# Convolution of a feed-forward layer: the left tap of every second block moved from ScalarE and GpSimd to VectorE, with a new order of turns

### What is the reference?

```python
def _L0_ffn_ref(x, w1, conv_w, conv_b, w2):
    ...
    h = bit_linear(x, w1)
    h = depthwise_conv1d(h.transpose(0, 2, 1), conv_w, conv_b)
    h = h.transpose(0, 2, 1)
    h = jax.nn.silu(h)
    return bit_linear(h, w2)
...
x = x + _L0_xattn_ref(_layernorm(x), ctx_1024, ...)
x = x + _L0_ffn_ref(_layernorm(x), ...)
x = x + _L1_xattn_ref(_layernorm(x), ctx_1024, ctx_1024, ...)
x = x + _L1_ffn_ref(_layernorm(x), ...)
```

### Which lines change?

For odd m, ScalarE writes only the centre tap; VectorE then adds the left tap and, one turn later, the right tap, both from the bank, and frees it; SiLU waits for the bank's release instead of GpSimd. For even m all stays, and the two `tap` tiles now serve the four even blocks of a stream by turns. The strings of turns of all five engines are new; in VectorE's the eight additional turns are included, in GpSimd's the eight that fall away are gone.

```diff
 TURNS = {
-    "sp": "01010010001010111001010001000110110011011011001010110111100",
+    "sp": "01010011000100110011010010001011001010001101101001111110011",
...
-    "pool": "0101001000000000101000000001110101100110011110101110100001000110101010001100110110101001010101010111"
-           "0111011101001110100",
+    "pool": "0101011000000000001000011001001001111010111010000100101010100100110001100101001111010101011001101111"
+           "0011010100000111111",
 }
...
-                nc.scalar.activation(st.hid[:, m, :].rearrange("p (b n) -> p b n", b=NB), h, ACT.Identity,
-                                     bias=conv_b[:, m:m + 1], scale=conv_w[:, m, 1:2])
-                if m >= 2:
-                    act.wait_ge(st.conv_ready, m - 1)
-                nc.scalar.activation(st.tap[:, m % 2, :, 1:S], h[:, :, 0:S - 1], ACT.Copy, scale=conv_w[:, m, 0:1]).then_inc(st.taps_ready, 1)
+                centre = nc.scalar.activation(st.hid[:, m, :].rearrange("p (b n) -> p b n", b=NB), h, ACT.Identity,
+                                              bias=conv_b[:, m:m + 1], scale=conv_w[:, m, 1:2])
+                if m % 2:
+                    centre.then_inc(st.taps_ready, 1)
+                    return
+                if m >= 4:
+                    act.wait_ge(st.conv_ready, m // 2 - 1)
+                nc.scalar.activation(st.tap[:, m // 2 % 2, :, 1:S], h[:, :, 0:S - 1], ACT.Copy, scale=conv_w[:, m, 0:1]).then_inc(st.taps_ready, 1)
 
             def ff_silu(st, m):
-                act.wait_ge(st.conv_ready, m + 1)
+                if m % 2:
+                    act.wait_ge(st.bank_free["B"], st.emptied("B", ("ffh", m)))
+                else:
+                    act.wait_ge(st.conv_ready, m // 2 + 1)
                 nc.scalar.activation(st.hid[:, m, :], st.hid[:, m, :], ACT.Silu).then_inc(st.s_ready, 1)
...
-            def conv_right(st, m):
+            def conv_outer(st, m):
                 b = "AB"[m % 2]
                 h = st.hid[:, m, :].rearrange("p (b n) -> p b n", b=NB)
+                psum = st.bank[b][:].rearrange("p (b n) -> p b n", b=NB)
                 dve.wait_ge(st.taps_ready, m + 1)
...
+                if m % 2:
+                    st.links.mark(nc.vector.scalar_tensor_tensor(out=h[:, :, 1:S], in0=psum[:, :, 0:S - 1], scalar=conv_w[:, m, 0:1],
+                                                                 in1=h[:, :, 1:S], op0=ALU.mult, op1=ALU.add))
+                    yield
+                    st.links.wait()
+                nc.vector.scalar_tensor_tensor(out=h[:, :, 0:S - 1], in0=psum[:, :, 1:S], scalar=conv_w[:, m, 2:3],
+                                               in1=h[:, :, 0:S - 1], op0=ALU.mult, op1=ALU.add).then_inc(st.bank_free[b], 1)
...
-                            conv_right(st, m)
+                            yield from conv_outer(st, m)
...
-                    elif what == "ffh" and s[1] < KH:
+                    elif what == "ffh" and s[1] in range(0, KH, 2):
...
-                        nc.gpsimd.tensor_tensor(h[:, :, 1:S], h[:, :, 1:S], st.tap[:, m % 2, :, 1:S], ALU.add).then_inc(st.conv_ready, 1)
+                        nc.gpsimd.tensor_tensor(h[:, :, 1:S], h[:, :, 1:S], st.tap[:, m // 2 % 2, :, 1:S], ALU.add).then_inc(st.conv_ready, 1)
```

More of the change, by code:

```diff
@@ L147 @@
-    "pool": "0101001000000000101000000001110101100110011110101110100001000110101010001100110110101001010101010111"
-           "0111011101001110100",
+    "sp": "01010011000100110011010010001011001010001101101001111110011",
+    "pe": "0010100100110010110011110000101011010010000000100111000101110001000000010110110011011011111111101100"
+           "1100000010001010001011101111111100010110000001110100000000000001000001100101000110111111101110111111"
+           "0011010111001100101110011111111011000010010110011110000011010001010110000101011000010110011010011101"
+           "0101101110001010101101110111011010011101011",
@@ new lines @@
+    "act": "0000101011011001110100010100010100101010001001011111010111000100001000100010000100111101111111111110"
+           "1000000000000010100100110010110111110010111011101011110111101001010010110001001000101110011000010010"
+           "1001011000101010010111110010101101110100110011001110111110101000000000011111111111",
+    "dve": "0001101100000001111101001001000001010000100000101100000101100011101100010000111100001110000000111100"
+           "0011110001111111000101100100000010000101000000111001000011011000110000110001111011001001011111111111"
+           "1111000111110010100110001010000000000000011011111010111011111110110011111111011000111000011110111100"
+           "0000000000001111111111111110000010011010010110000011011000111101100110101010111010111010000000000000"
+           "00000000000111111111111111111111111",
@@ L960, in layernorm_stats @@
                 nc.vector.tensor_scalar(st.var_eps[:], st.mv[:, :, 1], EPS, None, ALU.add).then_inc(st.var_ready, 1)
-            def conv_right(st, m):
+            def conv_outer(st, m):
                 b = "AB"[m % 2]
                 h = st.hid[:, m, :].rearrange("p (b n) -> p b n", b=NB)
+                psum = st.bank[b][:].rearrange("p (b n) -> p b n", b=NB)
                 dve.wait_ge(st.taps_ready, m + 1)
-                nc.vector.scalar_tensor_tensor(out=h[:, :, 0:S - 1], in0=st.bank[b][:].rearrange("p (b n) -> p b n", b=NB)[:, :, 1:S],
-                                               scalar=conv_w[:, m, 2:3], in1=h[:, :, 0:S - 1],
-                                               op0=ALU.mult, op1=ALU.add).then_inc(st.bank_free[b], 1)
+                if m % 2:
[5 more added lines that the diff above has]
+                                               in1=h[:, :, 0:S - 1], op0=ALU.mult, op1=ALU.add).then_inc(st.bank_free[b], 1)
             def magnitudes(st, m):
```

### What did one profiled run look like?

One profiled execution on the slowest core, in us unless ns is written; L12 is line 12 of the kernel. 1 busy time (PEld: TensorE's weight loads), 2 busy tenths in 40 slices (PEclk: granted clock), 3 DMA queues, 4 the chain that ended last, 5 costly groups with the idle time before them and its releaser, 6 DMA issues.

```text
span 383.4 us, 5298 instructions; the slowest of 8 cores (379.6 to 383.4 us)
## 1 busy us (share of the span) xinstructions
PE 336.2 (88%) x1924; PEld 272.7 (71%) x1924; DVE 236.9 (62%) x477; ACT 184.3 (48%) x314; POOL 192.4 (50%) x146
## 2 busy tenths in 40 slices
PE   0989999998775658597999988999999999999995
PEld 0645889976554345375588966887888888888885
DVE  2457967777978977877477765625435354265433
ACT  1543546357996423245375556344445453353520
POOL 0474358503466649318400012277678585666882
PEclk9999999999999888797899999999999999999999
DMA  7936400010700000003132200353464260753003
GB/s 155 279 88 72 114 3 0 2 16 6 152 2 0 2 0 0 2 1 58 43 124 84 48 34 5 110 143 143 148 216 147 87 216 19 256 196 110 2 0 109
DMA packets 33444, 30.58 MB, mean 80 GB/s; under 512 B 22354, under 2 KB 25452, under 8 KB 33420
## 3 DMA queue, kind: packets, MB, share of 16 engines
q1 hardware_dynamic: 31620, 27.32, 25.3%
q10 hardware_dynamic: 1800, 2.94, 2.9%
HBM read 28.51 MB, written 1.74 MB: 79 GB/s over the span
## 4 chain that ended last, share of the span: by engine, by line
PE 65%; DVE 18%; ACT 7%; DMA 4%; POOL 2%; issue 2%; ACTq 1%; DVEq 0%; SPq 0%; POOLq 0%
PE bank_A L733 11%; PE bank_B L733 10%; PE bank_D L620 8%; PE bank_C L747 6%; PE bank_D L747 6%; PE bank_A L593 4%; PE bank_C L606 4%; PE bank_B L593 4%; DVE arena L1200 3%; DVE arena L1193 3%; PE bank_B L646 2%; DMA xin<-in_x 2%; PE bank_D L574 2%; DMA arena<-comb_rows 2%; ACT xn L830 2%
## 5 line engine op out<-in xcount | busy, mean ns | idle before, releaser
L1224 DVE TENSOR_TENSOR w_lo<-raw_w,w_hi 128x768 fp32r<-128x768 f32 x34 | 45.6, 1355 | 40.8 <-ACT w_hi L894 40.8
L1347 POOL TENSOR_TENSOR u_lo<-arena,u_hi 128x512 fp32r<-128x512 f32 x34 | 46.3, 1369 | 28.2 <-ACT u_hi L923 28.2
L1341 POOL TENSOR_TENSOR arena<-arena 128x512 f32<-128x512 f32 x32 | 48.5, 1525 | 23.7 <-ACT arena L914 22.6
L1270 POOL TENSOR_TENSOR rstd<-var_eps,neg_half 128x4 f32<-128x4 f32 x8 | 8.1, 1014 | 95.8 <-DVE var_eps L960 95.8
L923 ACT ACTIVATE u_hi<-arena 128x512 fp32r<-128x512 f32 x34 | 21.4, 632 | 57.9 <-DVE arena L1248 55.6
L1248 DVE TENSOR_TENSOR arena<-arena,bank_B 128x512 f32<-128x512 f32 x34 | 23.0, 684 | 41.8 <-POOL arena L1341 35.4
L767 ACT ACTIVATE arena<-bank_C 128x512 f32<-128x512 f32 (+2 forms) x50 | 25.9, 527 | 39.7 <-PE bank_C L606 35.2
L620 PEld LDWEIGHTS bank_D<-vals,arena 128*128 128x128 f32 (+1 forms) x320 | 39.8, 195 | 4.3 <-DVE arena L1113 2.6
L620 PE MATMUL bank_D<-vals,arena 128*128 128x51 f32 (+3 forms) x320 | 40.2, 272 | 2.4 <-DVE arena L1113 2.4
L894 ACT ACTIVATE w_hi<-raw_w 128x768 fp32r<-128x768 f32 x34 | 28.1, 838 | 2.9 <-PE bank_D L747 2.8
L1327 POOL TENSOR_TENSOR arena<-arena 128x510 f32<-128x510 f32 x16 | 20.8, 1305 | 16.1 <-DVE arena L966 16.1
(11 more groups left out here) (173 smaller groups left out, 853.9 us busy)
## 6 DMA issues: line engine op xcount, KB each, us to landing
raw_w<-in_moe_w SPq DMA_DIRECT2D x34, 384.0 KB, 3.8
arena<-comb_rows SPq DMA_DIRECT2D x16, 512.0 KB, 5.6
raw_w<-in_ff_w ACTq DMA_DIRECT2D x4, 512.0 KB, 7.4
att_w<-in_att_w SPq DMA_DIRECT2D x6, 256.0 KB, 5.9
xin<-in_x SPq DMA_DIRECT2D x4, 256.0 KB, 7.6
out<-xr SPq DMA_DIRECT2D x4, 256.0 KB, 2.4
v_rows_scratch<-v_keys SPq DMA_DIRECT2D x4, 154.0 KB
v_rows<-v_rows_scratch SPq DMA_DIRECT2D x8, 72.0 KB, 4.0
```

The costliest lines, as they stand in the source:

```text
L1224: nc.vector.tensor_tensor(st.w_lo[:, n % SPLIT_SLOTS, :], st.raw[:, n % RAW_SLOTS, :], st.w_hi[:, n % SPLIT_SLOTS, :].bitcast(F32), ALU.su ...
L1341: nc.gpsimd.tensor_tensor(st.m_silu[:, n % 2, :], st.m_silu[:, n % 2, :], st.comb_b[:, c % 2, j, :], ALU.mult).then_inc(st.u_ready, 1)
L1347: nc.gpsimd.tensor_tensor(st.u_lo[:, n % 2, :], st.m_t[:, n % 2, :], st.u_hi[:, n % 2, :].bitcast(F32), ALU.subtract).then_inc(st.ulo_read ...
```

### How long did it take before?

| | before |
|---|---|
| time, median of 3 runs | 400.58 us (386.74 to 403.21) |
| profiled execution, its own time | 385.2 us |
| span of the slowest core in it | 383.4 us (cores 379.6 to 383.4) |
| granted TensorE clock, cores | 0.964 to 0.975 |
| busy: TensorE | 336.2 us (88%) |
| busy: VectorE | 236.9 us (62%) |
| busy: ScalarE | 184.3 us (48%) |
| busy: GpSimd | 192.4 us (50%) |
| chain that ended last | PE 65%, DVE 18%, ACT 7%, DMA 4%, POOL 2% |

### What happened to the run time?

Faster: a run takes 1.5% less time than it did.

| | before | after |
|---|---|---|
| time, median of 4 runs | 393.66 us (386.10 to 403.21) | 380.07 us (379.50 to 398.05) |
| ratio, 95% interval | | 0.9849 (0.9819 to 0.9880) |
| profiled execution, its own time | 385.2 us | 379.5 us |
| span of the slowest core in it | 383.4 us | 377.4 us |

The kernel became 1.5% faster, about 5.8 us of 386.4 us by that ratio. Both kernels have executions in which one die runs at a lower clock (the ones near 400 us); the ratio is taken without them. The plain means of the other executions, 386.4 and 379.9 us, lie 6.5 us apart, which the interval allows.

The account below looks back on a forecast made before the run. No single engine was taken to bound the changed part throughout: ScalarE paced 100 to 113 us, VectorE 122 to 134 us. From 386.74 us, -4 + 3 - 2.5, about -3.5 us, gave 383 us, range 376 to 398 us.

Parts of the forecast that it names:

- the term that was to bring it: New division of work in the convolution: -4 us, +3 us and -2.5 us, about -3.5 us in sum.
- The new order of turns may add or take 3 us elsewhere; I put it at nothing.: Outside the priced stretches: the engines' new order might add or take 3 us; counted as nothing.
- -4 us: Stretch with ScalarE busy (100 to 113 us): some three odd blocks' bank-to-SiLU ways, each 1.3 us shorter, lie on the path.
- +3 us: Stretch that VectorE fills (122 to 134 us): about four added VectorE passes of about 0.74 us cost 3 us.
- 2 to 2.5 us: Same VectorE-filled stretch: two or three fewer GpSimd additions shorten long VectorE writes, giving back 2 to 2.5 us.
- All eight passes fall on a VectorE that has no idle time: Rival: long writes stay long, +5.9 us, worse order 2 us more, about 394 us; no chance of its own given.

### Why was the prediction right, and where it was not?

The forecast was 383 us, 1% faster, in a range of 376 to 398 us; the median is 380.07 us and the ratio 0.9849. Direction and range hold; the gain was 5.8 us and not 3.5 us. The main cause of the measured gain is that VectorE has next to no idle time left in the convolution, 0.9 us where it was 7.5 us, so that the convolution takes 45.4 us after 50.6 us; and it takes both parts of the change for that: with the new division of work and the old order the kernel took 1.0006 of the time before (0.9982 to 1.0031), with the old division and the new order 0.9966 (0.9937 to 0.9995), with both 0.9849. That the length of the convolution counts in full is shown by the kernel with eight GpSimd additions put back: its order is that of the changed kernel, its convolution is 3.8 us longer, and it takes 4.1 us more. Besides this the convolution starts 2.0 us earlier, the second product takes 3.4 us longer, and about 2 us are won behind it. The forecast was partly lucky: the term that was put at nothing was needed for all of the gain, and the term that was to bring it brought nothing alone.

- **"The new order of turns may add or take 3 us elsewhere; I put it at nothing."** This is the step that failed. With the new division of work the order was worth 6.1 us (1.0006 to 0.9849 of 386.4 us), the whole of the gain; with the old division 1.3 us. (Seen from the other side, the division of work was worth 4.5 us with the new order and nothing with the old one.) About three quarters of the order's share, or more, came with the order up to the middle of the convolution alone (0.9886, 0.9849 to 0.9922): the first product starts earlier by some 2 us, and stream 1's input is transposed at 101 us and not at 107 us, so that stream 1's blocks come while stream 0's still run.
- **"-4 us" from the part paced by ScalarE.** The step failed too. Between 84 and 135 us the idle time of SiLU that ended with GpSimd's addition fell from 7.9 to 5.9 us, but 3.1 us that ended with VectorE's right tap came in, so that SiLU waited 9.3 us in all. With the old order the division of work shortened VectorE's convolution by 1.6 us in all and the kernel by nothing. And ScalarE did not pace that part in the kernel after: with its eight copies put back, the convolution grew by 0.5 us (the time of that kernel, 0.9873, has too wide an interval, 0.9805 to 0.9941, to tell by itself). The pace was set by VectorE, and its idle time was what could be won.
- **"+3 us" for the added passes, "2 to 2.5 us" back from GpSimd.** The mechanism was right. Over the whole convolution the eight passes add about 5.3 us (8 times 0.66 us, as each overlaps the next instruction a little), and VectorE's busy time rose by only 1.5 us. Of the 3.8 us between them, about 2.1 us are scalings, roundings and quantized tiles that became shorter (11.3 to 10.3 us and 3.8 to 2.8 us), 1.4 us are statistics of the next layer norm that the new order puts behind the convolution and that are not saved, and 0.2 us are shorter additions of the second product. The check by experiment is that with eight GpSimd additions put back beside the changed kernel, 4.1 of its 5.8 us were lost. I had left out the second way in which GpSimd costs time: it works in order, and its late scalings and additions made VectorE wait (2.1 us more idle time in that run).
- **"All eight passes fall on a VectorE that has no idle time", 394 us.** The rival did not come about, because VectorE did have idle time, 7.5 us in the convolution; the stretch from 122 to 134 us, where it had none, was not the whole of it.

Of the 7.1 us that VectorE is ahead at the end of the convolution, 3.4 us are lost before the second product is added, and that is the order and not the clock. Between the last magnitude and the last addition the three kernels with the old order in this part took 24.1 to 24.9 us (24.5 us the kernel before), and all five with the new order 27.4 to 27.9 us. The kernel with the new order up to the middle alone had the lowest granted TensorE clock there (0.72) and the shortest time (24.1 us), the kernel before 0.79 and 24.5 us. With the new order the first scaling starts 0.6 us later, 5.3 us after the last magnitude, the scalings and roundings take 15.2 us instead of 14.0 us from first to last, mostly because one rounding more is long (8.5 us of roundings after 7.5 us), and the rest lies between the last rounding and the last addition. In the timelines of VectorE, the first scaling and the third group of roundings, the kernel before and the kernel after:

```profile
146.13 1.46 DVE L1193 TENSOR_TENSOR arena<-arena 128x512 f32<-128x512 f32 x1 [2.60 <-ACT arena L767]
...
155.07 1.82 DVE L1200 TENSOR_SCALAR arena<-arena 128x512 bf16<-128x512 f32 x2
```

```profile
139.94 1.45 DVE L1204 TENSOR_TENSOR arena<-arena 128x512 f32<-128x512 f32 x1 [3.38 <-ACT arena L767]
...
148.83 2.90 DVE L1211 TENSOR_SCALAR arena<-arena 128x512 bf16<-128x512 f32 x2
```

Behind the second product the new order is ahead again: from there to the end the five kernels with it took 212.9 to 214.3 us and the three with the old one 214.8 to 216.7 us. Which turns do this was not taken apart by a run.

### What carries over to other kernels?

Where engines run fixed programs, a move of work from one engine to another and the order of the instructions are one change: here each alone moved the time by 0.34% at most, both together by 1.5%. Before a move is priced, add up the idle time of the engine that receives the work over the whole stage and ask whether the present order lets the work in; and price GpSimd work beside VectorE twice, once for VectorE's instructions that it blocks and once for those of its own that it delays. Read a new order behind the stage as well: here it lost about 3 us in the second product and won about 2 us after it. The Trainium skill, page "Perfetto Trace Analysis", section "Optimizing Scalar/DVE Operations", warns that moving work between GpSimd and VectorE might not help, since they share a port; here the move alone saved nothing (1.0006), but not over the ports: VectorE's scalings and roundings in the convolution fell from 11.3 to 8.9 us with it, and what was won was lost to the order. With an order made for it the move paid (0.9849).

### What did the runs show of the hardware?

- VectorE's tap with one input from PSUM and one from SBUF took 0.739 to 0.744 us on average and 0.73 to 0.75 us each time, whether GpSimd worked beside it or not; a scaling with both inputs in SBUF took 0.68 us alone and 0.69 to 1.78 us beside GpSimd, a rounding 0.41 us and up to 1.49 us.
- A GpSimd addition of 128x510 took 1.28 us as a rule where it added two tiles in place, and 1.04 us (1.15 us beside a VectorE scaling) where both inputs were the same tile and the output another; which of the two differences makes it shorter was not tested. The work put back in the experiment was thus somewhat smaller than the work taken away.
